# Attention in a gated cross-attention and expert block: products with ones in the even tiles replaced by one product that adds summed values

## The diff under test

DVE sums the context over positions 128 to 255 of each batch item, once for each chunk (`sum_positions`); PE multiplies these sums by Wh once, behind the scores of the last chunk (item `("C",)`); ACT and DVE split the result into a high and a low part, which are rows 0 to 7 and 32 to 39 of `sums`. In an even tile `mix` starts with one float32r product that adds the two rows of the batch item to all positions (`select`, whose one column is broadcast), and only the four products with A follow. Loads into `places` wait until the chunk that lay there is summed, and the mix of tile 0 waits for `sums` too. Two banks change places.

```diff
+    ctx_sums = sb("ctx_sums", [P, HEADS, B], AT_B + 68096)
+    sums = sb("sums", [P, D], AT_B + 66048, F32R)
+    select = sb("select", [P, B], AT_SEL, F32R)
...
-    O_bank, zT_bank, wo_bank, xn_bank, logit_bank = banks[3:5], banks[0:2], (banks[2], banks[6]), banks[5], banks[7]
+    O_bank, zT_bank, wo_bank, xn_bank, logit_bank = (banks[3], banks[5]), banks[0:2], (banks[2], banks[6]), banks[4], banks[7]
...
-        plan += [("V", 2), ("V", 3)] if c == 0 else []
+        plan += [("V", 2), ("V", 3)] if c == 0 else [("C",)] if c + 1 == CHUNKS else []
...
         def load_ctx(c):
             if c >= 2:
                 sp.wait_ge(s_done, HEADS * (c - 1))
+                sp.wait_ge(ctx_summed, c - 1)
...
         sp.wait_ge(s_done, HEADS * 3)
+        sp.wait_ge(ctx_summed, CHUNKS)
         for piece in range(EARLY):
             load_first(piece)
...
+        nc.gpsimd.memset(sums[:, :].bitcast(F32), 0.0).then_inc(sums_zero, 1)
+        pool.wait_ge(ident_in, 16)
+        nc.gpsimd.tensor_tensor(select[0:SUMS, :], ident[0:SUMS, 0:B], ident[0:SUMS, SUMS // 2:SUMS // 2 + B],
+                                ALU.add).then_inc(select_ready, 1)
...
         act.wait_ge(fill_done, fill[("W", 11)] + 1)
         for piece in range(EARLY):
             high_piece(nc, keep, act, piece)
+        act.wait_ge(fill_done, fill[("C",)] + 1)
+        act.wait_ge(sums_zero, 1)
+        nc.scalar.activation(sums[0:B, :], bank_of(("C",))[0:B, :], ACT.Copy).then_inc(sums_hi, 1)
         for j in range(4):
             take_gate(12 + j)
...
         def mix(i):
+
+            if i % 2 == 0:
+                nc.tensor.matmul(O_bank[0][:, :], select[0:SUMS, i // 2:i // 2 + 1].to_broadcast([SUMS, P]),
+                                 sums[0:SUMS, :], start=True, stop=False, skip_group_check=True)
             for h in range(HEADS):
-                for tc in range(2):
-                    s0 = (i % 2) * P
-                    weights = AT[:, h, s0:s0 + P] if tc == 0 else AT[:, h, S:S + P] if i % 2 else ones[:, :]
+                for tc in range(1 + i % 2):
+                    weights = AT[:, h, tc * P + (i % 2) * P:tc * P + (i % 2) * P + P]
                     last = nc.tensor.matmul(O_bank[i % 2][:, h * HD:(h + 1) * HD], weights,
-                                            V[:, 2 * (i // 2) + tc, h * HD:(h + 1) * HD], start=(tc == 0), stop=(tc == 1))
+                                            V[:, 2 * (i // 2) + tc, h * HD:(h + 1) * HD], start=(i % 2 == 1 and tc == 0),
+                                            stop=(tc == i % 2), skip_group_check=True)
             last.then_inc(o_done, 1)
...
+            if c + 1 == CHUNKS:
+                bank_free(("C",))
+                pe.wait_ge(ctx_summed, CHUNKS)
+                for h in range(HEADS):
+                    last = nc.tensor.matmul(bank_of(("C",))[0:B, h * HD:(h + 1) * HD], ctx_sums[:, h, :], wh[:, h, :],
+                                            start=True, stop=True)
+                last.then_inc(fill_done, 1)
             for j in range(4 if c + 1 < CHUNKS else 2):
...
                 if t == 0:
-                    pe.wait_ge(ones_set, 2)
+                    pe.wait_ge(sums_ready, 1)
+                    pe.wait_ge(select_ready, 1)
                     pe.wait_ge(at_ready, HEADS)
...
+        def sum_positions(c):
+            if c == 0:
+                dve.wait_ge(first_half, 16)
+            dve.wait_ge(ctx_in[c % 2], 16 * (c // 2 + 1))
+            nc.vector.tensor_reduce(ctx_sums[:, :, 2 * c:2 * c + 2],
+                                    ctxT(c).rearrange("p h (b s) -> p h b s", s=S)[:, :, :, P:S], X,
+                                    ALU.add).then_inc(ctx_summed, 1)
...
+            sum_positions(c)
             x_moments(4 * c + 6)
             x_moments(4 * c + 7)
...
+        sum_positions(CHUNKS - 1)
         for piece in range(RING):
             low_piece(nc, keep, dve, piece)
...
             weigh_positions(h)
+        dve.wait_ge(sums_hi, 1)
+        nc.vector.tensor_tensor(sums[SUMS // 2:SUMS // 2 + B, :], bank_of(("C",))[0:B, :], sums[0:B, :].bitcast(F32),
+                                ALU.subtract).then_inc(dve_evac, 1)
+        dve.wait_ge(dve_evac, len(by_dve))
+        nc.vector.sem_inc(sums_ready, 1)
```

More of the change, by code:

```diff
@@ L97 @@
 AT_END = AT_XT + 4096
-AT_TOP = AT_END + 2560
+AT_SEL = AT_END + 2560
+AT_TOP = AT_SEL + 32
 Q = 32
@@ L126 @@
 XL = 8
+SUMS = 64
 def high_piece(nc, keep, act, n):
@@ L235, in attention @@
     first_in, first_done = sem("first_in"), sem("first_done")
+    ctx_summed, sums_hi, sums_ready, sums_zero, select_ready = (sem("ctx_summed"), sem("sums_hi"), sem("sums_ready"),
+                                                               sem("sums_zero"), sem("select_ready"))
     logits_done = keep["logits_done"]
@@ L248, in attention @@
     by_act = {item: n + 1 for n, item in enumerate(x for x in plan if x[0] in "QW")}
-    by_dve = {item: n + 1 for n, item in enumerate(x for x in plan if x[0] in "TV")}
+    by_dve = {item: n + 1 for n, item in enumerate(x for x in plan if x[0] in "TVC")}
     turns = list(range(TILES))
```

## The computation

```python
# attention layer, on layernorm(x) and ctx
Q, K, V = xh @ Wh, ctxh @ Wh, ctxh @ Wh                       # per head, Wh is 128 x 128
scores = einsum("bshe,bthe->bhst", Q, K) / sqrt(128)
masked = scores * Dn                                          # Dn[h, s, t] is zero where t > s
A = maximum(abs(masked.sum(axis=0)), 1.0)                     # summed over the batch: one A for all 8
O = einsum("hst,bthe->bshe", A, V)
Y = layernorm_over_512(O) * gamma + beta
x = x + tanh(g_xattn) * (relu(xn @ wg) * Y) @ wo
# then a feed-forward layer: one shared expert, and 2 of 8 routed experts for each row
x = x + tanh(g_ffn) * (shared(xn2) + routed(xn2))
```

## The kernel as it stood

| what | value |
|---|---|
| median of 3 runs | 844.68 us |
| the profiled execution: time, span | 846.31 us, 844.5 us |
| PE busy, share of the span | 833.9 us, 99% |
| DVE busy, share of the span | 623.9 us, 74% |
| ACT, POOL busy | 260.5 us, 374.2 us |
| chain that ended last, PE's share | 91% |
| the same, L520 (`mix`) alone | 4% |
| granted PE clock, 40 slices | 9 of 9 tenths in each |
| weight piece `places<-in_w_up`, issue to landing | 3.0 us |
| DVE busy from 130 to 140 us, 140 to 150 us | 8.54 us, 9.10 us |

### Its profile

How to read it: one execution, slowest core, us unless ns; L and a number is a source line. 1 busy time by engine, 2 the same in 40 slices (tenths; PEclk the granted TensorE clock), 3 DMA queues, 4 the chain that set the end, 5 groups by cost and what they waited for, 6 DMA issues and landing times.

```text
span 844.5 us, 14627 instructions
## 1 busy us (share of the span) xinstructions
PE 833.9 (99%) x4268; PEld 733.5 (87%) x4268; DVE 623.9 (74%) x1380; ACT 260.5 (31%) x585; POOL 374.2 (44%) x463
## 2 busy tenths in 40 slices
PE   7999999999999999999999999999999999999998
PEld 6888889898888888888888888888888888888887
DVE  4543588886585546888888888988888888862785
ACT  4354423334523332222222222222222222222221
POOL 1211013222016629496871949496392680003470
PEclk9999999999999999999999999999999999999999
DMA  9991313332419945355451636454262431114493
GB/s 338 384 363 63 107 56 108 111 102 69 152 45 331 296 175 159 112 159 150 134 161 53 190 106 180 125 161 147 60 200 86 120 119 45 50 51 134 123 292 124
DMA packets 89335, 125.53 MB, mean 149 GB/s; under 512 B 10432, under 2 KB 41280, under 8 KB 89280
## 3 DMA queue, kind: packets, MB, share of 16 engines
q1 hardware_dynamic: 43840, 78.52, 30.2%
q10 hardware_dynamic: 40320, 29.44, 10.9%
q0 software_dynamic: 5120, 16.78, 5.9%
HBM read 87.48 MB, written 37.22 MB: 148 GB/s over the span
## 4 chain that ended last, share of the span: by engine, by line
PE 91%; POOL 3%; DVE 3%; DMA 1%; ACT 1%; issue 1%; SPq 0%; DVEq 0%; ACTq 0%
PE bank L160 46%; PE bank L1050 21%; PE bank L601 5%; PE bank L497 4%; PE pair L520 4%; POOL w L885 2%; PE bank L1053 1%; PE bank L506 1%; PE pair L497 1%; PE bank L623 1%; PE bank L483 1%; PE pair L1038 1%; PE bank L490 1%; DMA places<-in_ctxT 1%; POOL w L875 1%; PE bank L610 1%
## 5 line engine op out<-in xcount | busy, mean ns | idle before, releaser
L160 PE MATMUL bank<-w,xT_hi 128*128 (+2 forms) x1320 | 299.5, 369 | 0.0
L160 PEld LDWEIGHTS bank<-w,xT_hi 128*128 128x128 f32 x1320 | 248.9, 189 | 23.7
L1142 DVE STREAM_TRANSPOSE pair<-hid 32x192 f32<-32x192 f32 x608 | 236.4, 389 | 7.7
L885 POOL TENSOR_TENSOR w<-places,w 128x512 fp32r<-128x512 f32 (+1 forms) x136 | 173.2, 1276 | 0.7
L1050 PE MATMUL bank<-w,hT_hi 128*128 (+1 forms) x540 | 169.0, 394 | 0.0
L160 PE MATMUL bank<-w,xT_lo 128*128 (+2 forms) x660 | 165.3, 372 | 0.1
L985 ACT ACTIVATE hid<-bank 128x228 f32<-128x228 f32 x165 | 59.7, 362 | 310.6 <-DVE pair L1142 133.8
L160 PEld LDWEIGHTS bank<-w,xT_lo 128*128 128x128 f32 x660 | 122.9, 189 | 14.8 <-DVE xT_lo L1149 0.3
L875 POOL CAST w<-places 128x512 fp32r<-128x512 f32 (+1 forms) x128 | 76.3, 604 | 131.3 <-POOLq L911 116.6
L1134 DVE TENSOR_TENSOR hid<-hid,bank 128x228 f32<-128x228 f32 x165 | 63.1, 383 | 89.5 <-ACT hid L985 89.0
L1050 PEld LDWEIGHTS bank<-w,hT_hi 128*128 128x128 f32 x540 | 101.4, 188 | 22.0
(11 more groups left out here) (175 smaller groups left out, 944.9 us busy)
## 6 DMA issues: line engine op xcount, KB each, us to landing
places<-in_w_up SPq DMA_DIRECT2D x100, 256.0 KB, 3.0
places<-in_w_down SPq DMA_DIRECT2D x60, 256.0 KB, 3.0
slot_rows<-zeros SPq DMA_DIRECT2D x13, 768.0 KB, 11.3
xg<-slot_rows ACTq DMA_DIRECT2D x156, 64.0 KB
routed_rows<-out_sb ACTq DMA_DIRECT2D x39, 256.0 KB, 2.7
x_landing<-in_x SPq DMA_DIRECT2D x16, 256.0 KB, 8.2
places<-in_x SPq DMA_DIRECT2D x16, 256.0 KB, 2.8
xn_rows<-xn SPq DMA_DIRECT2D x16, 256.0 KB, 2.1
```

The lines of the kernel that those rows point to most:

```text
L160: mm = nc.tensor.matmul(keep["banks"][c][:, 0:n], xT[a][:, k, :], moving, start=(g == 0 and k == 0), stop=(g == 2 and k == KD - 1))
L885: nc.gpsimd.tensor_tensor(part(keep, 1, version % 2, piece - 1), raw(keep, n), part(keep, 0, version % 2, piece - 1).bitcast(F32), ALU.sub ...
L1142: last = nc.vector.transpose(hturn[b * Q:(b + 1) * Q, :, a * Q:(a + 1) * Q], hid[a * Q:(a + 1) * Q, HT:].rearrange("p (k n) -> p k n", n=P ...
```

## Timing with the edit

The edit hardly moved the run time (+0.31%).

The changed kernel takes 847.86 us (median of 6 runs, 847.09 to 849.04), the kernel before 844.86 us beside it: a ratio of 1.0031 with a 95% interval from 1.0021 to 1.0042. It is 3.0 us slower; 2.2 us faster were forecast, and the range, 839.8 to 845.2 us, does not hold it.

What follows compares the result with a forecast made beforehand. The tensor engine was taken to bound the second stage's tiles. 5.3 us saved in eight even tiles against 3.1 us lost (late start 2.8, earlier sums 0.3) gave 2.2 us faster: 842.5 us, range 839.8 to 845.2 us.

Steps and rivals of the forecast that it cites:

- The mechanism: Second-stage tiles: the tensor engine sets the pace, so what an even tile saves on it should mostly reach the end.
- The new product: Even tile's mix: one float32r product of 512 columns at about 0.23 us replaces eight instructions, saving 0.66 us a tile.
- The sums of the earlier chunks: Vector engine, chunks before the last: the sums lie in its idle time and should cost 0.3 us at most.
- The first mix later by 2.8 us: Start of second stage: first mix waits until about 108.2 us, 2.8 us later, including 0.9 us for the context product.
- The way to be slower that was named: Second-stage tiles: vector engine becomes the limit, keeping most of the saving; late start stays, 847 us; slower by over 0.2%: 0.12.

## Review

### Why the prediction was wrong

The mechanism held: PE sets the pace in the second stage, so what an even tile saves reaches the end; against it stands a later start of that stage. Two prices were set so low that the sign turned: the sum was 2.2 us faster, the stretches of the traces make 2.1 us slower, and of the 4.3 us between them 2.6 lie with the new product, 1.3 with the sums of the earlier chunks and 0.4 with the later first mix.

- **The new product, forecast at 0.23 us, so that an even tile saves 0.66 us and eight save 5.3.** This is the first step that failed, and the larger. The price was read from the products with wo, which follow one another with 128 rows each. The new product has 64 rows and stands between products of 128, and the trace shows no weights loaded ahead across it; an even tile saved 0.37 us, which makes the price of the product 0.52 us (0.89 us of products went), and the stretch from the first mix to the feed-forward layer saved 2.68 us. With 128 rows, the added ones all zero, an even tile saved 0.67 us, the forecast saving, the same stretch took 4.63 us less than before and the kernel 845.57 instead of 847.86 us.
- **The sums of the earlier chunks, forecast to lie in idle time of DVE at 0.3 us at most.** This is the second. DVE had the idle time, but each sum stood ahead of the moments (mean and variance) of two tiles that ACT needs first in its order, and PE waits for what ACT does next, the taking of tile 4 out of its bank: 1.1 us in the first chunk and 0.4 us in the second. Moved behind the moments, the sums cost nothing in the trace (65.87 us for that stretch, 65.88 before, 67.45 with the change), and on top of 128 rows and earlier weight loads this took the kernel from 843.04 to 841.66 us.
- **The first mix later by 2.8 us.** Nearly right: 3.17 us from the copy of the last V. The sum took 1.21 us (1.4 assumed), the high parts began at 97.02 us (97.1), the subtraction took 0.68 us (0.7) and the product with the sums 1.04 us (0.9); the loads that arrive one behind another made ACT wait once more for 0.95 us. The larger part, 1.95 us, comes of one wait: the first weight pieces wait for the sum of the last chunk, though they land where the chunk before it lay. With a wait for three chunks the first mix was 1.22 us late, most of it the product with the sums, and the kernel took 845.25 us.
- **The way to be slower that was named, DVE taking over as the limit.** It gave nearly the measured time, 847 us, but for the wrong reason: with all three repairs DVE still waits 4.7 us for the mix.

The main cause of the outcome: the 64-row product keeps half of the forecast gain, 2.68 us in place of 5.3, and the change costs more than that ahead of the second stage, 3.17 us by the late first mix (1.95 of it by the late loads) and 1.57 us in the first stage, nearly all by the sums. With the early loads, 128 rows and the sums behind the moments, the same idea took 841.66 us, 0.44% under the kernel before. Some 0.9 us of the measured 3.0 are not in the traces; runs with a lower mean clock fit most of them, which was not shown to be the cause.

The Trainium skill, TensorEngine Tiling (Array Packing), section Key Properties, says: "Mode switching requires drain". The traces here agree, as far as they go: with 64 rows among products of 128, loads wait on both sides of the product, 0.30 us a tile, and with 128 rows they do not. That a single product of 64 rows is such a switch of mode is argued from this, and no run shows it.

### What to carry to other kernels

Price an instruction by its neighbours: a product of another shape than those around it may cost more than its columns say, and filling it with zero rows can be cheaper than cutting it down. Idle time of an engine is room for new work only where the work stands behind what other engines need next; follow each engine's order to the one that sets the pace. When a buffer gets a new reader, let each later writer wait for the reader of its own place, not for the last of all.

### What the runs showed of the hardware

A weights load of 64 rows takes 182 ns and one of 128 rows 185 to 193 ns, so fewer rows saved next to nothing there, while the change of shape cost 0.30 us: from the logits to the transposes behind the mix 2.31 us with 64 rows and 2.01 us with 128. A mean granted clock of 0.998 or less came in 14 of 32 runs of the kernels with about 2 us of idle tensor engine ahead of the first mix, and in none of 67 runs of the others; whether that idle time is the cause was not seen.
